# Norm root moved onto the cross scores, weight loads and GpSimd's chains reordered

### What does this kernel compute?

```python
x = x + attn(layernorm(x), w_qkv, b_qkv, w_out, b_out)
# cross-attention
q, k, v = layernorm(x) @ Wq.T, ctx @ Wk.T, ctx @ Wv.T
dot = where(mask == 0, -inf, q @ k.T / sqrt(256))
x = x + softmax(dot) @ v
# feed-forward
def ternary(w):
    scale = max(mean(abs(w)), 1e-8)
    return clip(round(w / scale), -1, 1)
h = gelu(layernorm(x) @ ternary(W1).T + b1)      # W1: 1024 x 256
x = x + h @ ternary(W2).T + b2                   # W2: 256 x 1024
```

### Which lines change?

- The second norm's rows are centred only. Its inverse root now multiplies the cross scores, row by row, in the instruction that adds the mask, in place of the constant 1/16; that constant moves into wa_s.
- W1 is loaded behind the stacks, together with W2, and its sums are taken in slot 4 instead of ahead of slot 0; W2's are taken in slot 5 instead of slot 4, and the totals of both in slot 6 instead of 5, at an earlier place in the slot.
- GpSimd computes root (1, 0) ahead of all chunks, (1, 1) behind the first chunk of W2 and (2, 0) ahead of the last chunk, where it stood behind the chunks.
- The product of the last self-attention output goes ahead of the first cross output on TensorE.

```diff
-        TOTALS = HB + 1
+        TOTALS = HB + 2
...
-            ffn_weights(0)
             for unit in range(len(UNITS)):
                 for side, j in ((0, 0), (0, 1), (1, 0), (0, 2), (1, 1), (1, 2)):
                     stack(unit, side, j)
-            ffn_weights(1)
+            for i in range(2):
+                ffn_weights(i)
...
             pool.wait_ge(thr_ok, 2)
-            ternary(0, (0,))
             inverse_root(1, 0)
-            ternary(0, (1, 2, 3))
-            ternary(1, (0, 1))
+            ternary(0, range(4))
+            ternary(1, (0,))
             inverse_root(1, 1)
-            ternary(1, (2, 3))
+            ternary(1, (1, 2))
+            inverse_root(2, 0)
+            ternary(1, (3,))
...
                 pool.tensor_tensor(x_s[:, b, :], x1_s[:, b, :], b2_s[:], ALU.add).then_inc(xb2_ok, 1)
-                if b == HB - 1:
-                    inverse_root(2, 0)
...
-                act.copy(wa_s[:, m, :], banks[WA_BANK[m]][:, 0:D]).then_inc(wa_ok, 1)
+                act.activation(wa_s[:, m, :], banks[WA_BANK[m]][:, 0:D], ACT.Copy, scale=D ** -0.5).then_inc(wa_ok, 1)
...
             second_part(7)
-            weight_sum(0)
             shift_out(0)
...
-                if b == HB:
-                    weight_sum(1)
+                if b in (HB, HB + 1):
+                    weight_sum(b - HB)
...
             add_value_bias(1)
-            weight_sum(0, 0)
             for n in range(4, 8):
                 remainder(n)
...
                 row_max(b, 1)
+                if b == TOTALS:
+                    weight_totals()
...
-                if b == HB:
-                    weight_sum(1, 0)
+                if b in (HB, HB + 1):
+                    weight_sum(b - HB, 0)
                 if b >= 2:
                     heads_low(b - 2)
-                if b == TOTALS:
-                    weight_totals()
                 if b == B - 1:
-                    norm_rows(0)
+                    center_rows(0)
                 shift_low(b)
...
-            def norm_rows(b):
+            def center_rows(b):
                 after(dve, xtp_ok, b)
-                wait_root(1, b // HB)
-                normalize(xr_s[:], 1, b, xr_ok)
+                dve.wait_ge(mv_ok, HB * (HALVES + b // HB + 1))
+                dve.tensor_scalar(xr_s[:], x1_s[:, b, :], mv[:, 1, b, 0:1], None, ALU.subtract).then_inc(xr_ok, 1)
 
             def cross_max(b):
 
                 dve.wait_ge(s2_ok, b + 1)
                 after(dve, e2_ok, b)
-                dve.scalar_tensor_tensor(sc_s[:], banks[SC][0:S, 0:S2], D ** -0.5, mask_s,
+                wait_root(1, b // HB)
+                dve.scalar_tensor_tensor(sc_s[:], banks[SC][0:S, 0:S2], root[:, 1, 3, b:b + 1], mask_s,
                                          ALU.mult, ALU.add).then_inc(sc_ok, 1)
...
                 if b >= 2:
                     values_to_rows(b - 2)
+                if b == TOTALS:
+                    weight_sums()
                 scores(b, 2)
...
-                if b == TOTALS:
-                    weight_sums()
                 if b >= 1:
                     values(b - 1, 1)
...
             queries(2)
+            project(B - 1)
             cross_project(0)
-            project(B - 1)
             for b in range(2, B - 1):
                 x_slot(b)
```

More of the change, by code:

```diff
@@ L985, in _ @@
             divide(B - 2)
-            norm_rows(1)
+            center_rows(1)
             heads_low(B - 2)
@@ L990, in _ @@
             cross_reciprocal(0)
-            norm_rows(2)
+            center_rows(2)
             divide(B - 1)
             cross_max(1)
-            norm_rows(3)
+            center_rows(3)
             context_low(0)
@@ L1004, in _ @@
             cross_reciprocal(2)
-            norm_rows(4)
+            center_rows(4)
             cross_residual(1)
@@ L1010, in _ @@
                     context_low(b - 1)
-                norm_rows(b + 2)
+                center_rows(b + 2)
                 cross_reciprocal(b)
@@ L1019, in _ @@
             cross_max(5)
-            norm_rows(7)
+            center_rows(7)
             cross_reciprocal(5)
```

### What does the profiler show before the change?

The page is one execution under the profiler, slowest core; times in us unless marked ns, Lnnn a source line. Parts: engine busy times, 40 slices in busy tenths (PEclk is TensorE's granted clock), DMA queues, the critical chain, the costliest instruction groups (busy, mean ns, idle before and its releaser), DMA issues.

```text
span 154.2 us, 3831 instructions
## 1 busy us (share of the span) xinstructions
PE 144.7 (94%) x1427; PEld 125.3 (81%) x1427; DVE 100.7 (65%) x257; ACT 80.4 (52%) x182; POOL 74.3 (48%) x111
## 2 busy tenths in 40 slices
PE   6999999989998999999999991999999999999893
PEld 2468989888897899898779871988898988999792
DVE  0559995975686895797567623567578378649821
ACT  1587898475553664646364240333446978059300
POOL 3307555897000006879999988998601123010000
PEclk9999999999999999999999999699999999999999
DMA  4999756679997998533332000002111000030011
GB/s 129 352 303 336 260 150 178 180 210 249 216 262 230 282 238 205 208 129 134 126 140 107 0 2 0 0 4 68 51 30 34 26 4 2 4 100 34 0 68 68
DMA packets 11882, 19.73 MB, mean 128 GB/s; under 512 B 1972, under 2 KB 8820, under 8 KB 11608
## 3 DMA queue, kind: packets, MB, share of 16 engines
q1 hardware_dynamic: 11128, 18.53, 41.0%
q10 hardware_dynamic: 704, 0.90, 2.0%
q0 software_dynamic: 32, 0.07, 0.1%
HBM read 12.15 MB, written 0.92 MB: 85 GB/s over the span
## 4 chain that ended last, share of the span: by engine, by line
PE 50%; POOL 22%; SPq 11%; DMA 5%; issue 4%; ACT 3%; DVE 3%; ACTq 0%; POOLq 0%; DVEq 0%
SPq L323 11%; PE bank L1107 9%; PE bank L1375 7%; PE bank L1091 6%; POOL low_s L370 6%; POOL w_s L371 6%; PE bank L1332 6%; DMA k_st<-part_s 5%; POOL w_r L373 5%; PE bank L1142 5%; PE bank L1393 4%; PE bank L1386 3%; PE bank L1183 2%; PE bank L1085 2%; ACT h_s L647 1%
## 5 line engine op out<-in xcount | busy, mean ns | idle before, releaser
L574 ACT ACTIVATE pt_s<-bank 112x448 f32<-112x448 f32 x32 | 16.5, 542 | 12.8 <-PE bank L1210 12.7
L871 DVE TENSOR_REDUCE nmax<-bank 112x4 f32<-112x448 f32 x32 | 18.4, 615 | 1.2 <-PE bank L1199 1.0
L709 DVE BATCH_NORM_STATS2 stats<-x_s 112x6 f32<-112x256 f32 x24 | 9.6, 422 | 6.0 <-DMA x_s<-x 5.5
L1332 PE MATMUL bank<-p2t_s,ctx_r 125*128 125x112 f32 x96 | 13.3, 293 | 0.0
L458 POOL TENSOR_TENSOR x_s<-x_s,b_s 112x256 f32<-112x256 f32 x8 | 5.8, 736 | 14.4 <-DVE x_s L947 9.0
L370 POOL TENSOR_SCALAR low_s<-w_s,thr 128x512 f32<-128x512 f32 x8 | 12.6, 1580 | 0.2 <-POOL thr L438 0.2
L1183 PE MATMUL bank<-k_st,q_st 96*112 96x112 bf16 x128 | 11.9, 215 | 0.9 <-issue 0.4
L1332 PEld LDWEIGHTS bank<-p2t_s,ctx_r 125*128 125x128 f32 x96 | 12.6, 208 | 0.0
L371 POOL TENSOR_SCALAR w_s<-w_s,thr 128x512 f32<-128x512 f32 x8 | 12.6, 1570 | 0.0
L1183 PE MATMUL bank<-q_st,k_st 96*112 96x112 bf16 x128 | 11.9, 215 | 0.0
L1210 PE MATMUL bank<-ms_s,sel_s 128*112 128x112 bf16 x128 | 11.8, 215 | 0.0
(11 more groups left out here) (142 smaller groups left out, 377.0 us busy)
## 6 DMA issues: line engine op xcount, KB each, us to landing
ctx_t<-ctx_cols SPq DMA_DIRECT2D x4, 750.0 KB, 17.9
ctx_r<-ctx_rows SPq DMA_DIRECT2D x4, 750.0 KB
w_s<-w_t SPq DMA_DIRECT2D x2, 1024.0 KB, 10.2
q_st<-part_s SPq DMA_DIRECT2D x12, 112.0 KB, 2.6
k_st<-part_s SPq DMA_DIRECT2D x12, 112.0 KB, 2.3
q_st<-part_s SPq DMA_DIRECT2D x6, 224.0 KB, 4.2
k_st<-part_s SPq DMA_DIRECT2D x6, 224.0 KB, 5.8
x_s<-x SPq DMA_DIRECT2D x2, 448.0 KB, 6.6
```

Of the source, the lines that this page charges most:

```text
L574: act.activation(pt_s[:, g, :, :], banks[2 + g % 2][0:S, 0:GH * S].rearrange("p (h s) -> p h s", h=GH), ACT.Exp, scale=DH ** -0.5).then_in ...
L871: dve.tensor_reduce(nmax[:, b % 2, GH * g:GH * g + GH], banks[score_bank(b, g)][0:S, 0:GH * S].rearrange("p (h s) -> p h s", h=GH), AX.X, ...
L1332: mm = pe.matmul(banks[YY][:, S * m:S * m + S], ctx_r[:, b * CC + c, P * m:P * m + P], p2t_s[:, c, :], start=(c == 0), stop=(c == CC - 1))
```

### What were the times without the change?

| what | value |
|---|---|
| median of three runs | 157.4 us (156.71 to 160.13) |
| profiled execution: its time, its span | 155.99 us, 154.2 us |
| granted TensorE clock, mean over the span | 0.988 |
| TensorE busy | 144.7 us (94%) |
| VectorE busy | 100.7 us (65%) |
| ScalarE busy | 80.4 us (52%) |
| GpSimd busy | 74.3 us (48%) |
| chain that ended last, by engine | PE 50%, POOL 22%, issue of DMAs by SyncE 11%, DMA 5% |

### Faster or slower?

New time over old: 1.0145, so slower.

The changed kernel takes 157.85 us (median of 20 runs, 157.03 to 159.34), the kernel before 157.19 us beside it (20 runs, 154.17 to 160.72). The ratio is 1.0145 with a 95% interval of 1.0103 to 1.0187: 1 to 2% slower. It leaves out as slow every run over 1.5% above the fastest of its kernel, which takes out 13 of the 20 runs of the kernel before and none of the changed one, so that it is larger than the quotient of the two medians, 1.0042. The profiled span went from 154.2 to 156.2 us, at nearly the same mean granted clock (0.988 and 0.989).

A forecast was written before the change was run, and what follows sets the result against it. TensorE was taken to bound the kernel in the long run, but to wait here for GpSimd's chain. The terms -0.8 + 1.8, partly hidden, made about +0.4 us, giving 157.8 us, between 155.3 and 160.2.

The forecast's parts named there:

- slow spell: TensorE working slowly after standing, forecast behind the wait at row 6's cross scores, costing about 1.8 us.
- The old stall: VectorE's 4.62 us wait for the root of rows 4 to 7 until 94.88, forecast to leave this place.
- second stall: VectorE's wait for W2's last chunk, forecast to end at 111.1 us; row 6's scores start only 0.8 us sooner.
- The two shifts: Delays of GpSimd's last W2 chunk: totals 3.5 us later, plus a third root of 3.96 us ahead of it.
- the old spell: TensorE's slow products in the kernel before: twelve weighted-context products 2.57 us against 1.34 later; with scores, about 1.8 us lost.
- partly hidden, about +0.4 us: Forecast net change in time: -0.8 us for row 6's earlier scores, +1.8 us for TensorE's slow work, not fully counted.
- The loads counted as even: The stacks' landing and W1's sums at slot 4 were forecast to bring neither gain nor loss.

### Why was the prediction right, and which terms were off?

The main cause of the measured 1.45% is GpSimd's new order: the third norm's root, which waits until 103.3 us for its statistics, stands ahead of the last chunk of W2, so that the chunk ends at 111.62 us where it ended at 103.66. VectorE waits 4.11 us for it ahead of the cross scores of row 6, TensorE stands for 3.29 us behind that, and then works for a while at half its clock (the slow spell). With the root put behind the last chunk and nothing else altered, the ratio to the kernel before was 0.999 in place of 1.0145.

The forecast of 157.8 us lies beside the measured median of 157.85 us by luck. It was a rise of 0.4 us over 157.4 us; the profiled executions differ by 2.0 us, and the median of the kernel before, measured anew, was 157.19 us. What held is the mechanism: one stall goes, a second one and a slow spell come in its place.

- **The old stall goes.** The prediction said that centring without the root removes a wait of 4.6 us and the slow spell behind it. It did: the row that waited until 94.88 is centred at 91.78. Of the 5 to 6 us that this should free, 3.6 show at the cross scores of row 5, since the changed kernel was already 1.1 us late at those of row 2, ahead of this place (89.19 in place of 88.06).
- **The gain turns into a second stall.** This was the step that decided, and it held. The prediction added 44.8 us of GpSimd's work and 4.0 us for one more root to totals at 62.3 us and came to 111.1 us for the last chunk and to scores of row 6 that start 0.8 us sooner; measured were 111.62 and 0.19 us. Part of the half microsecond is a wait that the sum did not have: the root needs the statistics of rows 0 to 3, and GpSimd, ready for it at 103.08, stood 0.22 us for them.
- **The two shifts do not add as the sum had it.** It charged 3.5 us to the later totals and 4.0 us to the root. With loads, sums and totals put back where they had been, GpSimd had its totals 2.8 us sooner and the last chunk ended only 0.4 us sooner, because the roots then wait for their statistics, 2.14 and 1.09 us. So the sum came out nearly right because GpSimd's chain and the statistics arrive within 0.22 us of each other; the root's place alone keeps the stall, whatever the totals do.
- **The slow spell follows the stall.** Forecast at 1.8 us from the old spell, where the chain of the kernel before gives 1.6 (2.57 - 1.34 for the weighted context and 1.27 - 0.89 for the products behind it); measured at 1.67. With 16 products whose results are not used put into the time in which TensorE stood, the clock stayed full, the spell went, and the ratio was 1.0035. The Trainium skill, in "TensorE: Matmul & The Clock Gate", section "What's actually happening", describes two states, 1.2 and 2.4 GHz, between which the engine's activity switches; the trace agrees, with a granted clock of 0.50 from 116 to 118 us and 1.00 with the filler.
- **Where the size was off.** The sum of the earlier scores and the slow spell, -0.8 + 1.8, was taken as "partly hidden, about +0.4 us"; by the trace it is -0.19 + 0.57 + 1.67 = +2.05 us. The prediction gave no reason for hiding a part of it, and nothing was hidden: from 116 to 122 us TensorE was busy without a gap, and the span grew by the whole 2.0 us. The 0.57 us, from the scores of row 6 to the products with the rounding remainder of context 5, were not foreseen: when the last chunk is done, GpSimd makes five adds in a row that the chunk had held up, and beside them a VectorE norm row took 0.90 us in place of 0.40. With the adds held back it took 0.40 us. That shows their effect on VectorE; the end did not come sooner in that run, as TensorE was slow from 114 to 120 us, so what the adds cost in the end stays open.
- **The loads counted as even.** The wait of TensorE for the last stacks grew from 0.44 to 1.10 us, and the cross scores of row 1 came at 83.75 in place of 82.60. With loads, sums and totals put back, that wait was 1.45 us and those scores came at 83.50, so the later loads are not what makes most of this delay; its cause stays open. None of it reaches the end of the changed kernel, since the scores of row 6 wait for GpSimd anyway.

What the change could have brought is shown by moving VectorE's wait for the chunks, together with the third-norm rows, which need the chunks' room, behind the cross work of rows 5 and 6 that stood after it: the scores of row 6 then start at 107.92 though the chunk ends at 111.28, and the kernel takes 154.62 us, 0.9909 (0.9863 to 0.9954) of the kernel before.

### What carries over to other kernels?

When a wait for a slow engine's chain is removed, add up that chain again in its new order, with the arrival of each input, and look for the next place that waits for its end: the gain lasts no further than there. Put a wait for a shared room in front of the instruction that writes the room, not in front of independent work that happens to come earlier in the queue. And count a stall of TensorE with the slow work that follows it: here 3.29 us of standing cost another 1.67.

### What did the runs show of the hardware?

Beside GpSimd's adds on tiles of 112x256, VectorE's norm rows (one tensor input in SBUF) took between 0.41 and 0.90 us, and 0.75 us each when four came in a row; with no add beside them 0.40. The adds themselves took 0.73 us each with and without (five in 3.65 us beside the norm rows; 0.73 for one with no norm row beside it, in the kernel before). The masked scores, which read PSUM and SBUF, took 0.61 us with and without. The Trainium skill, in "GPSIMD Engine Reference", section "1. Specifications", says that the two engines share SBUF interfaces and contend for some kinds of VectorE instructions; the rows agree that only some are slowed, and no run here shows which property decides.

The moment at which TensorE's clock falls is not fixed by the stop: after a stop of 3.3 us that began at 110.6 and 110.9 us, the granted clock from 114 to 116 us was still 0.84 on average in the changed kernel, but already 0.50 in the run with the adds held back. Nor does a stop always bring it down: with the root behind the last chunk TensorE stood for 2.2 us in the profiled execution and the clock fell to 0.50, but three of ten executions of that kernel had a mean clock of 0.999 to 1.000. Their spans (153.1 to 153.7 us) against those of the other seven (154.1 to 155.4 us) show the price of a spell a second time: the medians are 1.5 us apart.
